# Masked keys shared by VectorE and ScalarE, GpSimd waits for them, and more zero products on TensorE ahead of the experts

### What does this kernel compute?

```python
h = concat([tok(x), txt(x_txt)], axis=1)
h = h + attn(layernorm(h))      # q, k rotated; causal softmax; projection
h = h + ffn(layernorm(h))       # argmax of a gate picks 1 of 4 experts, gelu between two products
# _apply_rope:
real = cos * ue - sin * uo      # one real number for each pair, the other is zero
```

### What was edited?

For every sequence from 1 on, VectorE now writes the keys of heads 0 and 1 of a group right after the rotation, and ScalarE those of heads 2 and 3. GpSimd waits, in steps 0 to 5, until VectorE has written its two keys of sequence `t+2` before the first `w_low` of the step, and the second `w_low` of the step comes after its small work; before, both stood behind it. TensorE's runs of zero products ahead of the first expert go from 7 to 22, and 6 are new behind the transposes of the first tile.

```diff
-        kz_ok = steps("kz_ok", "h0 h1 h2 h3")
+        KEYS_DVE = 2
+        kz_ok = steps("kz_ok", " ".join(f"h{j}" for j in range(KEYS_DVE, GRP)))
+        kz_dve = sem("kz_dve")
...
-            w_low(*w_halves[0])
             for t in range(B):
+                if t + 2 < B:
+                    pool.wait_ge(kz_dve, GRP + KEYS_DVE * (t + 2))
+                w_low(*w_halves[2 * t])
                 if t >= 1:
                     image_columns(t - 1)
...
-                for half in w_of[t]:
-                    w_low(*half)
+                w_low(*w_halves[2 * t + 1])
...
-                for j in range(GRP):
+                for j in range(2, GRP):
                     act.activation(kz[b % 3][:, j, :], rot[b % 3][:, 1, :], ACT.Identity, bias=zero[:, :],
                                    scale=headmask[:, j:j + 1]).then_inc(kz_ok.sem, 1)
...
+            def keys_by_head(b, n=2):
+
+                dve.wait_ge(rope.sem, rope.at(b))
+                if b >= 3:
+                    dve.wait_ge(sps.sem, sps.at(b - 3))
+                for j in range(n):
+                    v.tensor_scalar(kz[b % 3][:, j, :], rot[b % 3][:, 1, :], headmask[:, j:j + 1], None, ALU.mult)\
+                     .then_inc(kz_dve, 1)
...
                     rotate(t + 2, 1)
+                    keys_by_head(t + 2)
                 if t >= 1:
                     normalise(t - 1, 1)
...
-            first_keys()
+            keys_by_head(0, GRP)
             rotate(1, 0)
             rotate(1, 1)
+            keys_by_head(1)
             maxima(0)
...
-                pe.wait_ge(kz_ok.sem, kz_ok.at(b))
+                pe.wait_ge(kz_dve, GRP + KEYS_DVE * b)
+                if b >= 1:
+                    pe.wait_ge(kz_ok.sem, kz_ok.at(b - 1))
...
             last.then_inc(rows_ps, 1)
-            keep_awake(7, bank[7], onesb, cb[:, 0:512])
+            keep_awake(22, bank[7], onesb, cb[:, 0:512])
...
             expert_x(0, 0, 0)
+            keep_awake(6, bank[7], onesb, cb[:, 0:512])
```

More of the change, by code:

```diff
@@ L973, in batch @@
                     image(0)
[L975 to L979, removed]
             dve.wait_ge(ld_cb, 16)
```

### What did one profiled run look like?

The page is one execution under the profiler, slowest core; times in us unless marked ns, Lnnn a source line. Parts: engine busy times, 40 slices in busy tenths (PEclk is TensorE's granted clock), DMA queues, the critical chain, the costliest instruction groups (busy, mean ns, idle before and its releaser), DMA issues.

```text
span 271.1 us, 10837 instructions
## 1 busy us (share of the span) xinstructions
PE 221.4 (82%) x4285; PEld 180.5 (67%) x4287; DVE 192.7 (71%) x477; ACT 136.8 (50%) x286; POOL 95.0 (35%) x102
## 2 busy tenths in 40 slices
PE   0694475997889898989887979585999999999991
PEld 0462453765667576766655766433999999999991
DVE  5979689919949796978877667481666676767650
ACT  1046435685694949495867672300434434343430
POOL 4736210601434251607070734202233443443122
PEclk9997598699999999999999999657899999999999
DMA  4799300000404040322315022102221232223000
GB/s 136 254 338 413 141 2 2 4 2 2 155 8 157 2 178 23 115 86 50 154 12 226 5 74 75 61 1 75 73 59 54 59 93 69 57 63 100 21 12 0
DMA packets 7723, 23.13 MB, mean 85 GB/s; under 512 B 1860, under 2 KB 2246, under 8 KB 6528
## 3 DMA queue, kind: packets, MB, share of 16 engines
q1 hardware_dynamic: 5504, 16.63, 17.4%
q0 software_dynamic: 2176, 5.85, 7.4%
HBM read 18.42 MB, written 4.42 MB: 84 GB/s over the span
## 4 chain that ended last, share of the span: by engine, by line
PE 46%; DVE 32%; ACT 9%; issue 7%; DMA 3%; POOL 1%; POOLq 0%; SPq 0%; DVEq 0%
DVE mx_b L844 9%; PE banks L1348 5%; PE banks L1528 5%; PE banks L1531 5%; PE banks L1545 5%; DVE x L874 5%; PE banks L1529 4%; PE banks L1551 4%; PE banks L1548 4%; ACT probs L599 3%; PE banks L1227 3%; ACT kz L572 3%; PE banks L1201 2%; DVE rot L837 2%; DVE rot_a L829 2%
## 5 line engine op out<-in xcount | busy, mean ns | idle before, releaser
L684 ACT ACTIVATE junk<-banks,col 128x120 f32<-128x120 f32 x112 | 31.2, 362 | 56.9 <-PE banks L1531 47.5
L1528 PE MATMUL banks<-probs,wh 128*128 128x120 f16 x224 | 41.4, 220 | 1.2 <-DVE probs L1094 1.2
L1531 PE MATMUL banks<-probs,wl 128*128 128x120 f16 x224 | 41.4, 220 | 0.0
L1529 PE MATMUL banks<-probs,wh 128*128 128x120 f16 x224 | 41.4, 220 | 0.0
L470 POOL TENSOR_TENSOR wl<-shared,wh 128x1024 f16<-128x1024 f32 x16 | 33.9, 2133 | 18.5 <-ACT wh L625 18.5
L844 DVE TENSOR_REDUCE mx_b<-banks 128x8 f32<-128x512 f32 (+2 forms) x24 | 26.8, 1144 | 11.9 <-PE banks L1227 11.9
L500 POOL DMA_INDIRECT shared<-tokrows,from_rows x14 | 15.3, 1096 | 49.2 <-DVE shared L1118 30.8
L1545 PE MATMUL banks<-wh,probs 128*120 x112 | 30.8, 275 | 0.3 <-DVE probs L1110 0.2
L1551 PE MATMUL banks<-wl,probs 128*120 x112 | 30.6, 273 | 0.0
L1548 PE MATMUL banks<-wh,probs 128*120 x112 | 30.5, 273 | 0.0
L1528 PEld LDWEIGHTS banks<-probs,wh 128*128 x224 | 22.3, 100 | 1.4 <-issue 1.4
(11 more groups left out here) (191 smaller groups left out, 584.1 us busy)
## 6 DMA issues: line engine op xcount, KB each, us to landing
shared<-w_exp SPq DMA_DIRECT2D x8, 1024.0 KB, 5.5
tokrows<-rows SPq DMA_DIRECT2D x8, 256.0 KB, 4.4
rb<-rows_b SPq DMA_DIRECT2D x1, 1154.0 KB, 9.8
shared<-w_small SPq DMA_DIRECT2D x2, 512.0 KB, 6.2
shared<-patches SPq DMA_DIRECT2D x3, 296.0 KB, 3.9
shared<-w_patch SPq DMA_DIRECT2D x3, 256.0 KB, 4.5
rb<-rows_b SPq DMA_DIRECT2D x2, 256.0 KB, 4.4
tokrows<-rows SPq DMA_DIRECT2D x8, 64.0 KB
```

What stands on the lines that cost most here:

```text
L684: act.activation(gf[:, n, :], hidden[par][n // 4][:, (n % 4) * TS:(n % 4 + 1) * TS], ACT.Gelu, bias=col[:, bass.ds(e * KF + (6 + n), 1)], ...
L1528: mm(o, w[2 * k], xs[par][:, 0, k, :], start=k == 0, stop=False)
L1529: mm(o, w[2 * k], xs[par][:, 1, k, :], start=False, stop=False)
L1531: last = mm(o, w[2 * k + 1], xs[par][:, 0, k, :], start=False, stop=k == K2 - 1)
```

### What were the times without the change?

| what | before |
|---|---|
| median of three runs | 273.57 us |
| the profiled execution's own time | 273.12 us |
| its span | 271.1 us |
| busy PE / DVE / ACT / POOL | 221.4 / 192.7 / 136.8 / 95.0 us |
| mean granted clock of TensorE | 0.935 |
| `w_low`, L470, GpSimd, 16 times | 33.9 us, 2133 ns each |

### What was predicted before the run?

Steady attention steps were taken as bound by a ring of waits through VectorE, ScalarE and TensorE. Terms: -2.0 + 0.45 - 0.6 - 0.3 = -2.4 us, so 271.2 us, range 269.0 to 273.6.

### What happened to the run time?

New time over old: 0.9947, so faster.

| what | before | after |
|---|---|---|
| median, 20 runs each | 274.22 us | 273.01 us |
| ratio after / before | | 0.9947 (0.993 to 0.9964) |
| profiled execution's own time | 273.12 us | 271.39 us |
| its span | 271.1 us | 269.6 us |
| busy PE / DVE / ACT / POOL | 221.4 / 192.7 / 136.8 / 95.0 us | 225.8 / 193.4 / 131.0 / 94.8 us |

The kernel is 0.53% faster, 1.5 us by the ratio, where 2.4 us were forecast. The time lies in the range. The times follow the clock that TensorE was granted: of the twenty executions after, seven with a mean of 0.939 to 0.953 took 270.2 to 271.6 us, and thirteen with 0.921 to 0.933 took 272.7 to 273.7 us. A pair of traces is therefore read stage by stage, not by its spans.

What follows compares the result with a forecast made beforehand.

Steps and rivals of the forecast that it cites:

- Keys on the chain: Attention steps 1 to 5: ScalarE frees 0.83 us, VectorE pays about 0.45, net about 0.4 a step, 2.0 us off.
- GpSimd's wait: Attention step 1: GpSimd's subtraction moves away from VectorE's rotation, 1.12 us beside it and 0.50 without; 0.6 us off.
- The prologue: Before the attention's first maxima: VectorE writes two keys of sequence 1 there, giving 0.45 us back.
- The zero products: Ahead of the experts: fifteen more and six new cost about 1.6 us, save 1.7 to 2; about -0.3 us.
- The other side: Ahead of the experts: late clock rise, first tile delayed over 4 us, about 275 us; chance of slower 0.12.

### Why the prediction came out near on the attention, in part by luck, and was wrong on the zero products

**What made the kernel faster.** The gain comes from the attention alone, and the zero products ahead of the experts took a part of it back (alone they made the kernel 0.77 us slower). Each step of the attention goes round one chain of waits through VectorE, ScalarE and TensorE, and two edits made it shorter, which with their price in the prologue is worth 1.75 us: with both attention edits and 7 zero products as before, the kernel took 0.9936 of the time before (0.9909 to 0.9964). GpSimd's order alone, with all keys on ScalarE, gave 0.9946, 1.5 us. Sharing the keys with GpSimd's order as before gave 0.9977, 0.6 us. From the exponentials of step 0 to those of step 6 the traces show 91.02 us before, 89.66 with either edit alone, and 88.18 with both: the two act on different waits and add up. But VectorE's keys cost 0.55 us ahead of the first step, and the order costs nothing there.

**Keys on the chain.** The forecast for moving two of the four masked keys was 0.83 us off ScalarE and 0.45 us onto VectorE, net 0.4 us a step in steps 1 to 5. In the chain of waits it was 0.83 off and 0.56 on, net 0.27 us, or 1.35 us in five steps instead of 2.0. Two keys took VectorE 0.52 us, more than half of the 0.95 us for four.

**GpSimd's wait.** The forecast was 0.6 us, once, from the rotation of step 1, which fell from 1.12 to 0.50 us. What the prediction left out was that the same reorder also takes the end of GpSimd's subtractions off a small VectorE operation just ahead of the rotations, the multiplication of the row maxima by `half_of`: 0.42 to 0.51 us before and 0.26 us after, ahead of steps 2 to 5 (ahead of step 6 it fell from 0.50 to 0.40 only). So a steady step fell by 0.51 us, from 14.57 to 14.06, where 0.4 had been summed for keys alone. The keys were put too high and this term at nothing, and that the two errors nearly cancel is luck. In one place the reorder did nothing: ahead of the rotation of step 1 that multiplication still took 1.59 us (1.60 before), as GpSimd's subtraction starts as soon as ScalarE delivers and holds it until it is done:

```profile
67.96 2.13 POOL L472 TENSOR_TENSOR wl<-shared,wh 128x1024 f16<-128x1024 f32 x1 [10.83 <-ACT wh L628]
...
68.61 1.59 DVE L872 TENSOR_TENSOR mx_w<-mx_b,cf 128x96 f32<-128x96 f32 x1
```

68.61 + 1.59 = 70.20, just behind 67.96 + 2.13 = 70.09. The Trainium skill, "SBUF — State Buffer", section "Who interferes with whom", says that a VectorE instruction with two inputs in SBUF contends with a GpSimd instruction that reads SBUF, and that the later one is blocked for the whole of the other. These rows agree with it: an operation that took 0.26 us elsewhere ended with GpSimd's. In the kernel before, `rot_a` (one input in PSUM) took 0.38 us at 69.69 in the middle of GpSimd's subtractions (66.92 to 71.16), as it does without them.

**The prologue.** Forecast 0.45 us lost, for VectorE's keys of sequence 1 ahead of the first maxima. Measured 0.55 us: from the first rotation to the first multiplication by `half_of` it was 9.13 us instead of 8.58. Over the whole attention, the exponentials of step 6 come 2.84 us sooner after those of step 0 than before. With what is lost ahead of step 0 since the first rotation, 0.66 us, that is 2.2 us in the traces, against 2.15 forecast for the attention. With the two attention edits and 7 zero products the same sum of its trace is 1.9 us, and 1.75 us were measured by the ratio.

**The zero products: the step that failed.** The prediction said that 22 zero products ahead of the first tile and 6 behind its transposes cost 1.6 us and save 1.7 to 2, about -0.3 us. With them alone the kernel was 0.77 us slower (ratio 1.0028, 1.0006 to 1.0049), so this term was off by 1.1 us. The cost was nearly right: the first product came 6.62 us after the issue of the gather instead of 5.26, 1.4 us later. The saving was mis-sized. "4 x 0.43 = 1.7 us of full-speed work lost" took it that the first tile gets shorter by all that TensorE's clock had lost. It doesn't. The 24 products ahead of the second tile's transposes took 2.37 us at the half clock, with 12 zero products, and 2.12 us at the full one, with 22, or 99 ns and 88 ns each. At the full clock the three products of a group start 0.05 to 0.09 us apart, but a new group starts only every 0.22 to 0.30 us; the code sets weight addresses between the products, which may be the reason, but no run tested it. The 24 products behind those transposes do start every 0.05 us at times, against 0.10 us at half clock. Of that the third tile sees nothing: ScalarE's first gelus and VectorE's second split already come 0.54 and 0.51 us sooner behind the first product. VectorE's splits and ScalarE's gelus stand between the tiles, with the same durations in all traces. From the first product to the third tile's split it was 7.78 us before and 7.24 after: 0.54 us saved, against 1.4 us lost.

**The other side.** The prediction feared a late rise of the clock, with most of the 22 at 0.45 us. In both traces with 22 the clock rose after about eight of them, at 182.3 and at 185.0, so no profile shows that case. The loss came without it, from the count: with the whole change but 16 in place of 22 the transposes started 3.81 us after the gather instead of 5.05, the third tile was split after 12.90 us instead of 13.86, and the kernel took 0.991 of the time before.

Left open: what makes the granted clock, and with it the time, of one kernel's executions differ by 2 to 3 us. The single profiles show where it can happen, not how often.

### What carries over to other kernels?

Price a stretch at half clock by two traced pitches of the same instructions, one at each level, and by what else the stretch waits for, not by the clock's deficit. Work that only keeps TensorE busy should end when the awaited data lands: size it from the landing, counting each product at the level it will run at. Before moving work between engines, look for VectorE operations whose duration varies for one shape (0.26, 0.49, 1.60 us here), and at what GpSimd runs beside them: reordering GpSimd's work took as much off the steps as moving the keys did (1.36 us each), and cost nothing ahead of them.

### What did the runs show of the hardware that had not been expected?

The granted clock fell in places that differ between the profiled kernels, and one such fall costs nearly as much as the whole change gave. With GpSimd's order alone, TensorE went to half clock at 144.0, early in step 6, having been 67% busy from 143 to 144. Windows of that kernel (columns: us, busy us and count of PE, PEld, DVE, ACT and POOL, then PEclk, DMA share, GB/s):

```profile
144.00:148.00 4.00, 3.57 (x56) 2.72 (x57) 2.89 (x13) 3.97 (x7) 0.36 (x1) 0.50 0.40 152
```

Before, the same stretch was at full clock throughout, and the exponentials of steps 6 and 7 started 10.74 us apart; here it was 12.05 us, 1.3 us more. With the keys shared and GpSimd as before, the half clock ahead of the steps lasted from 45.1 to 55.3 us, where the kernel before had it from 44.8 to 51.6 us.
